# Accumulators closed, emptied and reopened in chunks of 512 columns

## What was changed

Runs that take over an accumulator right where the run before them closed are collected in `HANDED_ON` (runs that closed within the first sweep are left out). The unit that closes such a run does its low products chunk by chunk, both halves of the unit for 512 columns and then for the next 512, and signals the first chunk. The unit that opens the next run does its high products in the same way and waits for each chunk's emptying by itself. Such units wait for both halves of `a_high` or `a_low` at the start and release both at the end. All operations that empty an accumulator, at every run, become two of 512 columns.

```diff
+HANDED_ON = {r.before: r for r in sorted(RUNS, key=lambda r: r.first)
+             if r.before is not None and r.first == r.before.closed and r.before.last >= SWEEP}
+OPENED_BY_CHUNK = {r.first for r in HANDED_ON.values()}
+CLOSED_BY_CHUNK = {r.last for r in HANDED_ON}
+HANDED_NO = {r: n for n, r in enumerate(sorted(HANDED_ON, key=lambda r: (r.last, HANDED_ON[r].p, r.p)))}
...
-        def sum_taken(eng, run):
+        def sum_taken(eng, run, chunk=CH - 1):
             if run.has_partial:
-                wait(eng, dve_take, DVE_TAKES[run] + 1)
+                wait(eng, dve_take, CH * DVE_TAKES[run] + chunk + 1)
             else:
-                wait(eng, act_take, ACT_TAKES[run] + 1)
+                wait(eng, act_take, CH * ACT_TAKES[run] + chunk + 1)
+
+        def sum_closed(eng, run, chunk):
+            if chunk == 0 and run in HANDED_NO:
+                eng.wait_ge(first_chunk_closed, HANDED_NO[run] + 1)
+            else:
+                eng.wait_ge(pe_half, JB * splits_before(run.closed))
...
-                act.wait_ge(pe_half, JB * splits_before(r.closed))
                 if r.final and r.p != L1:
                     workspace_free(act, r.epilogue)
                     target = hsT if r.p == L2 else y
                 else:
                     partial_free(act, r)
                     target = partial_of(r.p, r.g)[:, :]
-                if r.p == L3:
-                    nc.scalar.activation(target, acc[:, r.bank, :], ACT.Copy, scale=alpha_col[:, 0:1])\
-                        .then_inc(act_take, 1)
-                else:
-                    nc.scalar.copy(target, acc[:, r.bank, :]).then_inc(act_take, 1)
+                for c in range(CH):
+                    sum_closed(act, r, c)
+                    mine = bass.ts(c, BANK)
+                    if r.p == L3:
+                        nc.scalar.activation(target[:, mine], acc[:, r.bank, mine], ACT.Copy, scale=alpha_col[:, 0:1])\
+                            .then_inc(act_take, 1)
+                    else:
+                        nc.scalar.copy(target[:, mine], acc[:, r.bank, mine]).then_inc(act_take, 1)
...
-                dve.wait_ge(pe_half, JB * splits_before(r.closed))
                 if r.p == L1:
                     target = partial[r.g][:, :]
                 else:
                     workspace_free(dve, r.epilogue)
                     target = hsT if r.p == L2 else y
-                dve.wait_ge(act_take, ACT_TAKES[first_run(r.p, r.g)] + 1)
+                sum_taken(dve, first_run(r.p, r.g))
                 if r.p in (L0, L3):
                     dve.wait_ge(self_added, before(r.epilogue, (L0, L3)) + 1)
-                if r.p == L3:
-                    nc.vector.scalar_tensor_tensor(out=target, in0=acc[:, r.bank, :], scalar=alpha_col[:, 0:1],
-                                                   in1=partial_of(r.p, r.g)[:, :], op0=ALU.mult, op1=ALU.add)\
-                        .then_inc(dve_take, 1)
-                else:
-                    nc.vector.tensor_tensor(target, acc[:, r.bank, :], partial_of(r.p, r.g)[:, :], ALU.add)\
-                        .then_inc(dve_take, 1)
+                for c in range(CH):
+                    sum_closed(dve, r, c)
+                    mine = bass.ts(c, BANK)
+                    if r.p == L3:
+                        nc.vector.scalar_tensor_tensor(out=target[:, mine], in0=acc[:, r.bank, mine], scalar=alpha_col[:, 0:1],
+                                                       in1=partial_of(r.p, r.g)[:, mine], op0=ALU.mult, op1=ALU.add)\
+                            .then_inc(dve_take, 1)
+                    else:
+                        nc.vector.tensor_tensor(target[:, mine], acc[:, r.bank, mine], partial_of(r.p, r.g)[:, mine], ALU.add)\
+                            .then_inc(dve_take, 1)
...
-            def multiply(unit):
-                g, j, k, products, sums = LOADS[unit]
+            def high_by_chunk(unit, mine):
+
+                g, j, k, _, _ = LOADS[unit]
                 s = SPLIT_NO[unit]
-                mine = [r for r in RUNS if r.p in products and r.g == g and r.first <= unit <= r.last]
-
-                for r in mine:
-                    if r.p == L0 and (k == 0 or unit < SWEEP):
-                        pe.wait_ge(part_done, (PART_OF[j, k] if unit < SWEEP else LAST_PART[j]) + 1)
-                    elif r.p != L0 and k == 0:
-                        pe.wait_ge(h_ready, NORM_OF[LAYER[r.p], j] + 1)
-                    if unit == r.first and r.before is not None:
-                        sum_taken(pe, r.before)
+                pe.wait_ge(act_half, JB * s + JB)
+                for r in sorted(mine, key=lambda r: HANDED_NO.get(r.before, -1) if r.first == unit else -1):
+                    for c in range(CH):
+                        if unit == r.first and r.before in HANDED_NO:
+                            sum_taken(pe, r.before, c)
+                        for jb in range(JB):
+                            b = j * GB + k * JB + jb
+                            for part in (h_high[LAYER[r.p] % 2], h_low[LAYER[r.p] % 2]):
+                                last = nc.tensor.matmul(acc[:, r.bank, bass.ts(c, BANK)], part[:, b, :],
+                                                        a_high[:, (JB * s + jb) % HIGH, bass.ts(c, BANK)],
+                                                        start=unit == r.first and jb == 0 and part is h_high[LAYER[r.p] % 2],
+                                                        stop=False)
+                last.then_inc(pe_high, JB)
+
+            def low_by_chunk(unit, mine):
+
+                g, j, k, _, _ = LOADS[unit]
+                s = SPLIT_NO[unit]
+                pe.wait_ge(dve_half, JB * s + JB)
+                for r in sorted(mine, key=lambda r: HANDED_NO[r] if r.last == unit and r in HANDED_NO else len(HANDED_NO)):
+                    for c in range(CH):
+                        for jb in range(JB):
+                            b = j * GB + k * JB + jb
+                            last = nc.tensor.matmul(acc[:, r.bank, bass.ts(c, BANK)], h_high[LAYER[r.p] % 2][:, b, :],
+                                                    a_low[:, (JB * s + jb) % LOW, bass.ts(c, BANK)],
+                                                    start=False, stop=unit == r.last and jb == JB - 1)
+                        if c == 0 and r.last == unit and r in HANDED_NO:
+                            last.then_inc(first_chunk_closed, 1)
+                last.then_inc(pe_half, JB)
+
+            def high_by_half(unit, mine):
+
+                g, j, k, _, sums = LOADS[unit]
+                s = SPLIT_NO[unit]
...
+            def multiply(unit):
+                g, j, k, products, _ = LOADS[unit]
+                mine = [r for r in RUNS if r.p in products and r.g == g and r.first <= unit <= r.last]
+
+                for r in mine:
+                    if r.p == L0 and (k == 0 or unit < SWEEP):
+                        pe.wait_ge(part_done, (PART_OF[j, k] if unit < SWEEP else LAST_PART[j]) + 1)
+                    elif r.p != L0 and k == 0:
+                        pe.wait_ge(h_ready, NORM_OF[LAYER[r.p], j] + 1)
+                    if unit == r.first and r.before is not None and r.before not in HANDED_NO:
+                        sum_taken(pe, r.before)
+                if unit in OPENED_BY_CHUNK:
+                    high_by_chunk(unit, mine)
+                else:
+                    high_by_half(unit, mine)
+                if unit in CLOSED_BY_CHUNK:
+                    low_by_chunk(unit, mine)
+                else:
+                    low_by_half(unit, mine)
```

More of the change, by code:

```diff
@@ L223 @@
 BIAS_AT = [SWEEP + at for at in (26, 24, 8, 10)]
+assert all(RESIDUAL_AT[p] <= STATS_AT[p][0] <= STATS_AT[p][1] for p in STATS_AT)
+assert all(ACT_NORM_AT[p][0] <= ACT_NORM_AT[p][1] for p in ACT_NORM_AT)
+assert all(BIAS_AT[g] > PART_SUM[LAST_PART[g]] + PART_LOW_AT[LAST_PART[g]] for g in range(NG))
 X_AFTER = (7, 1, 35, 38)
@@ L429, in build_gnn @@
         pe_half = sem("pe_half")
+        first_chunk_closed = sem("first_chunk_closed")
         act_take = sem("act_take")
@@ L784, in add_own @@
                 if e.run.has_partial:
-                    dve.wait_ge(act_take, ACT_TAKES[first_run(e.p, e.g)] + 1)
+                    sum_taken(dve, first_run(e.p, e.g))
                     target = partial_of(e.p, e.g)[:, :]
@@ L1160, in multiply, with low_by_half @@
                     last.then_inc(pe_high, 1)
+            def low_by_half(unit, mine):
+                g, j, k, _, sums = LOADS[unit]
+                s = SPLIT_NO[unit]
                 for jb in range(JB):
```

## The computation

```python
h = relu(layernorm(x)); x = x + L0(h)   # (d * (A + I) * d) @ h @ W.T + b, d = rowsum(A + I) ** -0.5
h = relu(layernorm(x)); x = x + L1(h)   # relu((A @ h) @ Wm.T + bm) into a GRU cell with state h
h = relu(layernorm(x)); x = x + L2(h)   # (A / rowsum) @ h @ Win + (A.T / colsum) @ h @ Wout
h = relu(layernorm(x)); x = x + L3(h)   # relu((aA + (1-a)I) / deg @ h @ W.T + b)
```

## Where the time went without the edit

| what | before |
|---|---|
| time, median of 3 runs (lowest to highest) | 1113.34 us (1112.4 to 1116.88) |
| the profiled execution's own time | 1110.52 us |
| its span | 1108.7 us |
| TensorE matmul busy | 1033.6 us (93%), 4592 instructions |
| VectorE busy | 837.1 us (76%), 1089 instructions |
| ScalarE busy | 702.1 us (63%), 1006 instructions |
| DMA moved | 320.46 MB, mean 289 GB/s |
| matmuls into `acc`, high x high, high x low, low x high | 406.9, 398.6, 340.0 us |
| VectorE's `a_low` from `raw`, 500 operations | 583.8 us, 1220 ns each |
| VectorE's emptying of `acc`, line 813, 128 x 1024 | 1222 to 1224 ns (medians) |

### Its profile

The page is one execution under the profiler, slowest core; times in us unless marked ns, Lnnn a source line. Parts: engine busy times, 40 slices in busy tenths (PEclk is TensorE's granted clock), DMA queues, the critical chain, the costliest instruction groups (busy, mean ns, idle before and its releaser), DMA issues.

```text
span 1108.7 us, 13057 instructions
## 1 busy us (share of the span) xinstructions
PE 1033.6 (93%) x4592; PEld 831.3 (75%) x4592; DVE 837.1 (76%) x1089; ACT 702.1 (63%) x1006; POOL 60.2 (5%) x46
## 2 busy tenths in 40 slices
PE   1599998999999999999999999999999999999996
PEld 1478886778787777677767788778788878888875
DVE  6687895997474979744769888859638864488996
ACT  2886678645344765745567778757537863477863
POOL 0111122010000000000000000000000000000000
PEclk9999999999999999999999999999999999999999
DMA  9999999767454787744557899968758985499984
GB/s 382 421 421 420 419 415 388 261 221 279 157 190 152 266 341 267 264 152 153 196 205 274 312 370 384 341 232 308 299 190 348 336 340 183 161 343 350 363 299 161
DMA packets 44992, 320.46 MB, mean 289 GB/s; under 512 B 5120, under 2 KB 5376, under 8 KB 6528
## 3 DMA queue, kind: packets, MB, share of 16 engines
q1 hardware_dynamic: 44928, 319.64, 75.7%
HBM read 317.53 MB, written 2.10 MB: 288 GB/s over the span
## 4 chain that ended last, share of the span: by engine, by line
PE 46%; DMA 3%; ACT 2%; issue 2%; DVE 2%; POOL 0%; ACTq 0%; DVEq 0%
PE acc L1152 28%; PE acc L1173 14%; DMA raw<-a_rows 3%; PE E L1081 2%; ACT a_high L717 2%; DVE a_low L1018 1%; PE E L1101 0%; PE E L1104 0%; ACT work L596 0%; PE E L1067 0%; PE E L1114 0%; POOL rstd L569 0%; PE E L1107 0%; PE E L1108 0%; DVE h_low L763 0%
## 5 line engine op out<-in xcount | busy, mean ns | idle before, releaser
L1018 DVE TENSOR_TENSOR a_low<-raw,a_high 128x1024 fp32r<-128x1024 f32 x500 | 583.8, 1220 | 173.6 <-PE acc L1173 89.2
L717 ACT CAST a_high<-raw 128x1024 fp32r<-128x1024 f32 x372 | 371.2, 1051 | 149.3 <-DMA raw<-a_rows 68.4
L1152 PE MATMUL acc<-a_high,h_high 128*128 128x512 f32 x1280 | 406.9, 399 | 38.2 <-DVE h_low L897 22.9
L1152 PE MATMUL acc<-a_high,h_low 128*128 128x512 f32 x1280 | 398.6, 393 | 0.0
L1173 PE MATMUL acc<-a_low,h_high 128*128 128x512 f32 x1280 | 340.0, 391 | 5.1 <-DVE a_low L1018 5.0
L1152 PEld LDWEIGHTS acc<-a_high,h_high 128*128 128x128 f32 x1280 | 238.0, 189 | 97.1 <-DVE h_low L897 23.8
L1173 PEld LDWEIGHTS acc<-a_low,h_high 128*128 128x128 f32 x1280 | 239.9, 188 | 60.0 <-DVE a_low L1018 9.7
L1152 PEld LDWEIGHTS acc<-a_high,h_low 128*128 128x128 f32 x1280 | 242.3, 189 | 52.1
L715 ACT ACTIVATE a_high<-raw 128x1024 fp32r<-128x1024 f32 x128 | 134.4, 1053 | 56.4 <-issue 38.6
L569 POOL TENSOR_TENSOR rstd<-veps,mhalf 128x8 f32<-128x8 f32 x12 | 29.0, 2420 | 779.4 <-DVE veps L744 779.4
L703 ACT ACTIVATE raw<-raw 128x1024 f32<-128x1024 f32 x30 | 31.4, 1050 | 13.8 <-DMA raw<-a_cols 13.8
(11 more groups left out here) (106 smaller groups left out, 507.9 us busy)
## 6 DMA issues: line engine op xcount, KB each, us to landing
raw<-a_rows SPq DMA_DIRECT2D x186, 1024.0 KB, 5.9
raw<-a_cols SPq DMA_DIRECT2D x89, 1024.0 KB, 5.5
held<-a_rows SPq DMA_DIRECT2D x14, 1024.0 KB, 14.0
held<-a_cols SPq DMA_DIRECT2D x11, 1024.0 KB, 14.0
x<-x_in SPq DMA_DIRECT2D x4, 512.0 KB, 14.0
out<-x SPq DMA_DIRECT2D x4, 512.0 KB, 7.7
par<-params SPq DMA_DIRECT2D x1, 707.5 KB, 14.7
brow<-rows SPq DMA_DIRECT2D x2, 64.0 KB, 13.1
```

The source lines that it names most:

```text
L717: nc.scalar.copy(target, source).then_inc(act_half, 1)
L1018: nc.vector.tensor_tensor(a_low[:, h % LOW, :], new[:, bass.ts(jb, GC)], a_high[:, h % HIGH, :].bitcast(F32), ALU.subtract).then_inc(dve_h ...
L1152: last = nc.tensor.matmul(acc[:, r.bank, bass.ts(c, BANK)], part[:, b, :], a_high[:, (JB * s + jb) % HIGH, bass.ts(c, BANK)], start=unit = ...
```

## Forecast, written ahead of the run

The prediction took TensorE to set the pace from about 200 us on. About 7.5 us gained at seven hand-ons, less small costs at the end and waits for VectorE, made about 7 us less: 1106.3 us, range 1101.5 to 1111.5.

## Measured

Run time went down by 1.1%.

| what | before | after |
|---|---|---|
| time, median (lowest to highest) | 1114.32 us, 6 runs (1112.4 to 1117.67) | 1102.33 us, 6 runs (1099.73 to 1108.0) |
| ratio of the times, 95% interval | | 0.9893, 0.9865 to 0.9921 |
| span of the profiled execution | 1108.7 us | 1099.1 us |
| TensorE busy, instructions | 1033.6 us, 4592 | 1033.9 us, 4592 |
| VectorE busy, instructions | 837.1 us, 1089 | 838.4 us, 1101 |

Faster by about 11.9 us (8.8 to 15.0 by the interval). No engine does less: what went is idle time of TensorE. In the new kernel L1163 is the high product of an opening unit, L1178 the low product of a closing one, L1197 and L1223 the same products elsewhere, L650 and L832 the emptying of `acc`, L1086 a transposition into `E`.

What follows compares the result with a forecast made beforehand.

Steps and rivals of the forecast that it cites:

- TensorE sets the pace: From about 200 us on TensorE bounds the kernel: busy for all 70.00 us from 640 to 710 us, VectorE for 62.31.
- Seven waits of 12.0 us by the list of waits: Waits of TensorE at accumulator hand-ons: 4.7 us in two, 4.1 in three, 3.2 in two, together 12.0 us.
- One hand-on in detail: Low products from 554.22 us: copy starts at 556.23, takes 1.01 us; next product at 557.56, 1.53 us late.
- Each wait shrinks by 0.75 us (one run closing) to 1.5 us (two), seven by 5 to 10 us, 7.5 in the middle: At the seven hand-ons of accumulators: waits shrink by 0.75 to 1.5 us each, 5 to 10 us in all.
- the prediction's own rule: At hand-ons: with two runs closing nothing of the wait stays; with one, about 0.75 us is left.
- With two runs closing, nothing stays: At hand-ons closing two runs: first chunk closes after two of eight low matmuls, its copy ends before the other six.
- A chunk's copy takes near 0.72 us: Emptying 512 columns of an accumulator: near the 0.72 us of ScalarE's other 512-column operation.
- the 0.4 us that was set down for ScalarE: At each take, two operations instead of one cost ScalarE some 0.4 us more, mostly off the path.
- 0.15 us at the end, 0.5 us given back: Last take and projection come about 0.15 us later; perhaps 0.5 us of the gain returns as waits for VectorE.
- The way to slower, TensorE starved by VectorE: Halved takes and later release of a_high and a_low starve TensorE: 12.8 us over 32 takes, about 1122 us; slower: 0.05.

## Looking back

### Why the prediction was right, and where its sum was too small

The main cause of the gain: TensorE no longer stands idle when an accumulator passes from one run to the next. Seven such hand-ons cost it 13.1 us in the profiled execution before and 1.5 us after, 11.6 us less; from the transposition ahead of the first hand-on to the end the changed kernel takes 819.9 instead of 831.5 us, 11.6 us less. The times say 1114.3 to 1102.3 us, ratio 0.9893 (0.9865 to 0.9921). A faster clock is not the cause: the mean granted clock of TensorE was 0.989 over 25 runs of the kernel before and 0.990 over the six of the changed one, and of those 25 runs the fastest, 1108.95 us, had 0.993 and the slowest, 1120.52 us, 0.983, so that a difference of 0.001 goes with about 1 us.

- **TensorE sets the pace, so its idle time at a hand-on is time of the kernel.** Right. TensorE's busy time is the same, 1033.6 and 1033.9 us, and waits for VectorE's `a_low` are 5.0 us before and 4.9 after. With the closing unit of before put back, 6.5 us of idle time stayed and the kernel took 1105.8 us; with the opening unit of before put back, 13.5 us stayed and it took 1112.0 us; with only the emptying halved, 14.1 us stayed and it took 1116.1 us. Within the noise of the times they follow the gaps, not how early the emptying starts: with the opening unit of before VectorE's emptying began as early as in the changed kernel and the gain did not come (ratio 0.9982, 0.9956 to 1.0007).
- **Seven waits of 12.0 us by the list of waits.** The number of hand-ons is right. The waits are idle time behind the modelled end of a matmul; counted from the end of issue they are 13.1 us, 1.1 us more.
- **One hand-on in detail: ScalarE's copy of 1.01 us, then 0.3 us to restart.** This was misread. The accumulator that is reopened there, near 557 us, is emptied by VectorE; its addition starts at the same 556.23 us, takes 1.22 us and ends at 557.45, and the next product starts 0.10 us later, at 557.56. In the trace before (L813 is VectorE's emptying of `acc`):

```profile
556.23 1.22 DVE L813 TENSOR_TENSOR partial<-acc,partial 128x1024 f32<-128x1024 f32 x1 [1.83 <-PE acc L1173]
```

  In the changed kernel the first product there starts (553.27) before ScalarE's copy does (553.53). The 1.53 us of idle time stand. That the price of half an emptying came out near all the same is luck: VectorE's half takes 0.69 us, ScalarE's other operation, from which it was taken, 0.72.
- **Each wait shrinks by 0.75 us (one run closing) to 1.5 us (two), seven by 5 to 10 us, 7.5 in the middle.** This is the term that was mis-sized: the hand-ons gave 11.6 us, above its upper bound of 10. First, the 1.5 us are the one hand-on that was worked out, and four of the others were longer (2.78, 2.23, 1.98 and 1.58 us; the mean of the seven is 1.88). By the prediction's own rule, all of the 12.0 us but 0.75 at each of the two hand-ons with one closing run, the term would have been 10.5. Second, at the two hand-ons with one closing run, where 0.75 us each were to stay, no gap stayed, and 3.56 us went. The way was not the one forecast. ScalarE's copy did not come early: it started 1.48 and 1.33 us after the first of the low products, whose issue takes 0.91 us, because casts stand ahead of it in ScalarE's program. But the unit that opens there opens two runs, and begins with the one whose accumulator had long been free: 1.81 us of matmuls under which the handed one is emptied. The first of the two in the changed kernel (L1178 is the closing unit's low product, L1163 the opening unit's high product, L650 ScalarE's copy; the handed accumulator's first product is the one at 778.64):

```profile
775.92 1.07 PE L1178 MATMUL acc<-a_low,h_high 128*128 128x512 f32 x4
776.83 0.39 PE L1163 MATMUL acc<-a_high,h_high 128*128 128x512 f32 x1
...
777.40 1.06 ACT L650 COPY ybuf<-acc 128x512 f32<-128x512 f32 x2
...
778.64 0.39 PE L1163 MATMUL acc<-a_high,h_high 128*128 128x512 f32 x1
```

  The time of 1102.3 us still lies in the range stated, 0.8 us above its lower end; it does so by the width of the range, not by the sum.
- **With two runs closing, nothing stays.** Right at four of five. The exception is 1.5 us where both runs are emptied by ScalarE: its program empties them in the other order than TensorE closes and opens them. In the changed kernel:

```profile
481.06 1.97 PE L1178 MATMUL acc<-a_low,h_high 128*128 128x512 f32 x8
482.67 2.05 ACT L650 COPY partial<-acc 128x512 f32<-128x512 f32 x4 [5.09 <-PE acc L1178]
...
484.38 0.47 PE L1163 MATMUL acc<-a_high,h_high 128*128 128x512 f32 x1 [1.35 <-ACT partial L650]
```

  The copies start 1.6 us after the first low product, when the run that closes second has its first chunk, and TensorE resumes at 484.38, about when the third of four copies (0.51 us each) ends at 484.2. That another order would remove it was not tried.
- **A chunk's copy takes near 0.72 us.** Too long: ScalarE's takes 0.59 us and VectorE's addition 0.69, against 1.01 and 1.22 for 1024 columns. Two halves one behind the other overlap a little and take 1.07 and 1.29 us, 0.06 to 0.07 us more than one whole, not the 0.4 us that was set down for ScalarE; over the whole kernel ScalarE's busy time grew by 1.0 us and VectorE's by 1.3. With only the emptying halved the seven gaps grew by 1.0 us in all, and the ratio was 1.0015 (0.9988 to 1.0042).
- **0.15 us at the end, 0.5 us given back.** The wait before the last projection grew from 1.54 to 1.77 us. A new wait of 1.65 us ahead of a transposition, for VectorE's residual, gave a part back, and 1.6 us of other waits ahead of the last projections went. They nearly cancel.
- **The way to slower, TensorE starved by VectorE.** It did not happen: the waits for `a_low` are those named above. The later release of whole units cost nothing that the trace shows.
- **What the chunks are worth by themselves** was not asked. With run after run, in the order of the change but with emptying of 1024 columns, the idle time is 5.4 us and the kernel took 1104.9 us (ratio 0.9917, 0.9893 to 0.9942): two thirds of the idle time saved in the traces are the order of the runs and the early signal, one third the halves. The times alone do not separate this kernel from the changed one.

That emptying can overlap at all rests on the banks. Here VectorE emptied one chunk from 552.18 us while TensorE wrote the other banks until 553.27. The Trainium skill, in "PSUM — Partial Sum Buffer", section "Summary: rules for kernel authors", says to read PSUM while a matmul runs from a different bank (or at least a different quadrant) and to guard by bank; the trace agrees as far as it goes, since the chunk that was emptied lay in another bank than those being written. No run here tried a smaller piece than a bank.

The changed kernel reached the transposition ahead of the first hand-on 2.0 us later than the kernel before (279.2 and 277.2 us). The kernel with run after run and whole emptying, which up to there has the same work as the kernel before, reached it at 279.1, so no part of the change is shown to cost it.

### What to carry to other kernels

When the accumulators are fewer than the runs in flight, look at the first matmul of each run: its wait holds the whole copy that empties the accumulator plus latencies on both sides. Order the products of the closing and of the opening unit run after run, with one in a free accumulator first, and signal each run (or each bank) as it closes; that was two thirds of the saved idle time here, and cutting into banks the rest. The opening end is the one that cannot be left out: changed alone (with the emptying in halves) it took the gaps from 13.1 to 6.5 us, the closing end alone left 13.5. The engine that empties must also come to it in time: where a cast that waited for a DMA stood ahead of the copy, the early signal was worth nothing and the gap was 4.1 us. That it should empty in the order in which the opener needs the accumulators is read from the 1.5 us that stayed, and was not tried.

### What the runs showed of the hardware

- After an idle stretch of TensorE the granted clock sometimes falls from 2.4 to 1.2 GHz for some microseconds. It did after 2.67 us of waiting for `h_low` in the kernel with the closing unit of before (clock 0.50 from 712 to 718 us, 0.426 us a matmul instead of 0.227), and did not after the 2.62 us wait at the first hand-on of the kernel before, whose clock is 1.00 from 284 to 300 us. So a gap can cost more than its length. It also happened at hand-ons: after five of the twelve hand-on gaps of 1.95 to 4.06 us in the six traces, and after none of the shorter ones. The shortest of the five, in the kernel with only the emptying halved (1.84 us behind the modelled end, 2.00 from the end of issue), first in the timeline, then as a stretch (busy us and instructions of PE, PEld, DVE, ACT, POOL, then granted clock, DMA share, GB/s):

```profile
787.24 0.99 PE L1197 MATMUL acc<-a_high,h_high 128*128 128x512 f32 x2 [1.84 <-ACT ybuf L650]
788.03 1.05 PE L1197 MATMUL acc<-a_high,h_low 128*128 128x512 f32 x2
```

```profile
786.00:792.00 6.00, 4.76 (x14) 3.81 (x15) 4.20 (x4) 3.92 (x6) 0.00 (x0) 0.72 0.99 366
```

  How often it happened in the timed runs is not known; the traces of the kernel before and of the changed one have none of it between the first hand-on and the last matmul, so it is no part of the 11.6 us.
- The Trainium skill, "TensorE: Matmul & The Clock Gate", section "Wait — 56ns, not 53.3ns?", gives 426.7 ns from start to start at 512 columns and 1.2 GHz, with which 0.426 us agrees, and 215.7 ns at 2.4 GHz. These fp32r matmuls, each with a weight load of its own, took 227 ns in the steady stretches, and the measurement decides.
